# Folded projection weights, a rotated score row and new engine orders in an attention and FFN block

### What is the reference?

```python
def block(x, Wq, bq, Wk, bk, Wv, bv, Wo, bo, w_gate, w_up, w_down):   # x: (2, 1024, 128)
    xn = layernorm(x)
    Q, K, V = xn @ Wq + bq, xn @ Wk + bk, xn @ Wv + bv
    raw = Q @ K.T / sqrt(128)                       # per batch, 1024 x 1024
    w_attn = softmax(where(causal, -inf, raw)) @ V
    Kc, Vc = mean of K, V over groups of 4 keys     # 256 keys
    c_attn = softmax(Q @ Kc.T / sqrt(128)) @ Vc
    sparse = zeros, with the 64 largest of each row of raw in their places
    s_attn = softmax(sparse) @ V                    # the zeros take part
    attn = (w_attn + c_attn + s_attn) / 3 @ Wo + bo
    ffn = (silu(xn @ (w_gate/127).T) * (xn @ (w_up/127).T)) @ (w_down/127).T   # hidden 384, int weights
    return x + attn + ffn
```

### Which lines change?

- Weights are handed over transposed. A constant column (layer-normalised rows sum to zero) lets `D*W + (b - sum W)` act on `xn + 1` and give `xn @ W + b`, so the biases go into the weights. `Wq·Wk^T` and `Wv·Wo` are multiplied once (`w_fold`). Each chunk has one projection `u`; the keys, and the input of V·Wo, are `xn + 1` (`x1T`). The FFN weights need no transposes. The keys' second moment needs one product per batch instead of three, and one compressed array serves K and V.
- Each score row starts in SBUF at its diagonal tile (rotated), with 128 extra columns; the masked diagonal is made from PSUM into those columns, so the causal row is one contiguous stretch and the sparse selection's row stays unmasked. Both row maxima come from one stage (`norms`), right after the evacuation.
- The layer-norm and threshold chains of GpSimd shrink to one power each, the rest is on VectorE. `ratios` is one instruction and a separate `scale_comp`.
- `near`, `pick`, `raw`, `evac` and `attend` are split into smaller stages; rings: compressed scores 7 to 5, signs 4 to 5, sparse probabilities 4 to 5. All four order strings and the order of the stores are new.

```diff
+            def w_aug_():                                   # VectorE
+                chain(v.tensor_reduce(w_rest[:, 0, :], w_in[:, 0:3, :], AX_X, ALU.add))
+                chain(v.tensor_tensor(w_rest[:, 1, :], b_in[:, :], w_rest[:, 0, :], ALU.subtract))
+                for i in range(3):
+                    v.tensor_scalar(w_aug[:, i, :], w_in[:, i, :], float(D), w_rest[:, 1, i:i + 1], ALU.mult,
+                                    ALU.add).then_inc(w_aug_ready, 1)
+            def w_fold(n):                                  # TensorE
+                lhsT, rhs = (w_aug[:, 0, :], w_aug[:, 1, :]) if n == 0 else (w_aug[:, 2, :], w_in[:, 3, :])
+                mm(bank("w_fold", n)[:, 0:D], lhsT, rhs, start=True, stop=True).then_inc(fill_sem("w_fold", n), 1)
-            def project(name, i, c):                        # TensorE, for Q, K and V
-                mm(bank(name, c)[:, :], w_in[:, i, :], xnT[:, c * CW:(c + 1) * CW], start=True,
-                   stop=True).then_inc(fill_sem(name, c), 1)
+            def u(c):
+                mm(bank("u", c)[:, :], w_qk[:, :], x1T[:, c * CW:(c + 1) * CW], start=True,
+                   stop=True).then_inc(fill_sem("u", c), 1)
...
-            def ffn_weights(n):
-                for j in range(NH):
-                    last = turned(bank("ffn_weights", n)[:, j * P:(j + 1) * P], src)
...
-            def ln(c):                                      # GpSimd, six steps
+            def ln_pow(c):
+                g.tensor_tensor(rstd[:, c * CT:(c + 1) * CT], ln_tmp[:, 0, :], half_pow[:, 0, :],
+                                ALU.pow).then_inc(rstd_ready, 1)
-            def guess(c):                                   # GpSimd, eight steps
+            def dev_pow(c):
+                g.tensor_tensor(dev[:, 1, :], dev[:, 0, :], half_pow[:, 1, :], ALU.pow).then_inc(dev_ready, 1)
...
+            def evac(t, h):                                 # VectorE
+                for n, (a, b) in enumerate(pieces(t)):
+                    at = (a - cut) % S
+                    ins = v.tensor_scalar(row[:, at:at + b - a], score_bank[h][:, a - h * HALF:b - h * HALF], 0.0,
+                                          None, ALU.add, ALU.max, accum_out=maxes[:, r, 1 + n:2 + n])
+                    if a <= cut < b:
+                        ins = v.tensor_tensor_reduce(out=row[:, S:S + P], in0=score_bank[h][:, d:d + P],
+                                                     in1=causal[:, :], scale=1.0, scalar=MASKED, op0=ALU.add,
+                                                     op1=ALU.max, accum_out=maxes[:, r, 0:1])
...
-            def mask(t):
-                diag = scores[:, t % XR, w - P:w]
-                dve.wait_ge(sparse_ready, t + 1)
-                chain(v.tensor_tensor_reduce(out=diag, in0=diag, in1=causal[:, :], scale=1.0, scalar=MASKED,
-                                             op0=ALU.add, op1=ALU.max, accum_out=maxes[:, r, 0:1]))
...
                 if which == 0:
-                    a_(p_causal[:, t % 3, 0:w], scores[:, t % XR, 0:w], ACT.Exp, bias=nmax[:, r, 0:1],
+                    a_(p_causal[:, t % CAR, 0:w], scores[:, t % XR, S + P - w:S + P], ACT.Exp, bias=nmax[:, r, 0:1],
                        accum_out=zsum[:, r, 0:1]).then_inc(exp_causal, 1)
```

More of the change, by code:

```diff
@@ L20 @@
 LOWEST = -3.4e38
+GROUPS = (2, 2, 2, 2, 2, 2, 2, 2)
+STORE_ORDER = (1, 0, 3, 2, 4, 5, 7, 9, 6, 10, 8, 11, 13, 12, 15, 14)
 TENSOR_ORDER = """
[L37 to L50, removed]
@@ L51 @@
-turn,14,1@4 turn,15,1@3 turn,14,2@0 attend,13@1 turn,14,0@4 turn,15,2@0 turn,15,0@1 attend,14@3
-attend,15@4
+warm_up w_fold,0@0 xnT,0@1 u,0@2 raw,0,0 xnT,1@3 moment,0@4 w_fold,1@0 raw,0,1 cq,0@2 raw,1,0 muvar,0@1
+u,1@4 raw,1,1 raw,2,0 raw_comp,0 vo,1@3 raw,2,1 raw,3,0 raw,3,1 up,0,0@0 raw_comp,1 xnT,2@2 raw_comp,2
+gate,0,0@1 raw,4,0 raw_comp,3 up,0,1@4 vco,0@3 gate,0,1@0 raw,4,1 cq,1@4 up,0,2@3 check,0@4 raw_comp,4
+muvar,1@1 raw,5,0 gate,0,2@4 vo,0@1 turn,0,1@2 up,1,0@0 raw,5,1 turn,0,2@1 turn,1,1@3 raw,6,0 turn,0,0@2
@@ new lines @@
+attend,0@1 raw_comp,5 turn,1,2@3 attend_part,0,0 raw,6,1 xnT,3@2 turn,1,0@3 attend_part,0,1 vo,3@2
+gate,1,0@3 raw,7,0 moment,1@4 u,3@2 raw,7,1 raw_comp,6 attend,1@0 attend_part,1,0 check,1@4 attend_part,1,1
+up,1,1@4 raw_comp,7 u,2@2 down,0@4 raw,8,0 turn,2,0@2 turn,2,2@4 turn,3,0@0 cq,3@2 turn,2,1@4 turn,3,1@0
+raw,8,1 raw_comp,8 turn,3,2@1 gate,1,1@4 attend,3@1 vco,1@3 attend_part,3,0 muvar,3@2 up,1,2@3
+attend_part,3,1 gate,1,2@0 check,2@2 raw,9,1 raw,9,0 attend,2@3 vo,2@2 attend_part,2,0 raw_comp,9
@@ new lines @@
+turn,12,2@3 turn,13,1@1 turn,12,0@2 turn,13,2@0 turn,13,0@1 attend,13@0 attend,12@2 attend_part,13,0
+attend_part,12,0 check,7@3 down,2@1 attend_part,13,1 attend_part,12,1 turn,14,1@3 turn,14,2@4 turn,14,0@1
+turn,15,1@0 turn,15,2@2 turn,15,0@4 attend,15@2 attend,14@1 attend_part,15,0 attend_part,15,1
+attend_part,14,0 attend_part,14,1
+"""
+VECTOR_ORDER = """
+consts2 consts ln_stats,0 w_aug ln_apply,0 ln_stats,1 ln_apply,1 ln_stats,2 evac,0,0 moment,0 kbar,0 cq,0
+evac,0,1 muvar,0 norms,0 evac,1,0 guess,0 evac,1,1 evac,2,0 ln_stats,3 evac,2,1 evac_comp,0 norms,1
@@ new lines @@
+ln_apply,2 evac_comp,1 evac,3,1 evac,3,0 sides,0 evac_comp,2 flip,0 flip,1 aims,0 near,0 near,1 closest,0
+evac_comp,3 closest,1 cq,1 pick,0 hidden,0,0 verdict,0 evac,4,0 norms,2 muvar,1 sparse,0 hidden,0,1 sums,0
+evac,4,1 evac,5,0 sides,1 evac_comp,4 sums,1 evac,5,1 aims,1 flip,2 guess,1 ln_apply,3 flip,3 near,2 near,3
+norms,3 hidden,0,2 evac,6,0 evac,6,1 closest,2 evac_comp,5 closest,3 norms,4 pick,1 moment,1 norms,5 kbar,1
+evac_comp,6 verdict,1 sides,2 sparse,1 flip,4 evac,7,0 sums,2 evac,7,1 down_add,0 sums,3 finish,1
@@ new lines @@
+evac_comp,7 aims,2 flip,5 near,4 norms,6 closest,4 finish,0 near,5 hidden,1,0 cq,3 closest,5 evac,8,1
+muvar,3 pick,2 evac,8,0 evac_comp,8 norms,7 verdict,2 guess,3 sparse,2 sides,3 sums,4 finish,3 hidden,1,1
+evac,9,0 sums,5 finish,2 evac,9,1 aims,3 flip,6 flip,7 near,6 near,7 evac,10,0 hidden,1,2 cq,2 closest,6
+closest,7 evac,10,1 pick,3 evac,11,0 evac_comp,9 verdict,3 norms,8 sparse,3 sides,4 norms,9 sums,6 aims,4
+norms,10 down_add,1 sums,7 flip,8 flip,9 finish,4 finish,5 evac_comp,10 near,8 near,9 closest,8 closest,9
@@ new lines @@
+muvar,2 pick,4 evac,11,1 verdict,4 sparse,4 hidden,3,0 sums,8 evac,12,0 guess,2 norms,11 sums,9 evac,12,1
+hidden,3,1 hidden,3,2 evac,13,0 sides,5 flip,10 flip,11 near,10 near,11 closest,10 closest,11 aims,5
+norms,12 pick,5 finish,7 evac_comp,11 verdict,5 sparse,5 evac,13,1 evac_comp,12 sums,10 evac,14,0 down_add,3
+evac_comp,13 finish,9 evac,14,1 norms,13 finish,6 sums,11 evac,15,0 evac,15,1 sides,6 flip,12 flip,13
+near,12 aims,6 closest,12 near,13 closest,13 pick,6 hidden,2,0 verdict,6 sparse,6 sides,7 finish,10
@@ L53 @@
+evac_comp,14 norms,14 finish,8 sums,12 aims,7 flip,14 flip,15 near,14 sums,13 evac_comp,15 hidden,2,1
+norms,15 hidden,2,2 near,15 closest,14 closest,15 pick,7 verdict,7 sparse,7 sums,14 finish,11 down_add,2
+finish,13 sums,15 finish,12 finish,15 finish,14
 """
 SCALAR_ORDER = """
-xnT,0 K,0 xnT,1 V,0 K,1 Q,0 Q,1 V,1 softmax,0,1 vo,0 count,0,0 count,0,1 count,1,0 count,0,2 count,1,1
-count,2,0 count,2,1 count,1,2 xnT,2 xnT,3 count,0,3 K,2 K,3 count,0,4 count,1,3 ffn_weights,0
-ffn_weights,1 count,0,5 count,1,4 count,0,6 count,2,2 count,2,3 up,0,0 V,2 up,0,1 V,3 softmax,0,0
@@ L58 @@
[L58 to L62, removed]
@@ L73 @@
[L73 to L80, removed]
@@ L81 @@
[L81 to L85, removed]
@@ L86 @@
-pick,6 finish,7 sums,10 down_add,3 verdict,6 mask,11 sparse,6 down_add,2 sums,11 mask,12 mask,13 finish,8
-near,7 sums,12 pick,7 finish,9 sums,13 verdict,7 sparse,7 finish,10 finish,11 mask,14 mask,15 sums,14
-finish,12 sums,15 finish,13 finish,14 finish,15
+w_fold,0 x1T,0 u,0 x1T,1 xnT,0 xnT,1 w_fold,1 u,1 count,0,0 count,0,1 count,1,0 count,1,1 count,0,2
+count,2,0 count,2,1 gate,0,0 x1T,2 softmax,0,1 vo,1 up,0,0 count,1,2 gate,0,1 up,0,1 count,0,3 vco,0
+softmax,1,1 softmax,0,0 count,1,3 count,2,2 softmax,1,0 xnT,2 count,2,3 softmax,2,0 softmax,0,2 softmax,1,2
@@ L89 @@
+softmax,15,2 turned,14,2 turned,15,2 turned,14,0 turned,15,0 turned,15,1 turned,14,1
 """
 GPSIMD_ORDER = """
[L91 to L100, removed]
+consts ln_pow,0 xn16,0 ln_pow,1 xn16,1 u16,0 ln_pow,2 compress,0 compress,1 dev_pow,0 dequant,0 xb,0
@@ L320, in attention_ffn_block, with group, group_rows, cut_of @@
         stored = sem("stored")
-        def row_tile(t):
-            p = t // 2 if t < NT - TB else (2 * NT - TB) // 2 - 1 - t // 2
-            return 2 * p + t % 2
+        STARTS = [sum(GROUPS[:g]) for g in range(len(GROUPS))]
+        NG0 = STARTS.index(TB)
+        assert sum(GROUPS) == NT
+        ROWS = []
+        for g, n in enumerate(GROUPS):
+            first = STARTS[g] if g < NG0 else NT - (STARTS[g] - TB) - n
+            ROWS += range(first, first + n)
+        def row_tile(t):
+            return ROWS[t]
+        def group(g):
```

(130 more changed lines are left out.)

561 lines of the change are left out of this document (285 added, 276 removed).

### What does the profiler show before the change?

The page is one execution under the profiler, slowest core; times in us unless marked ns, Lnnn a source line. Parts: engine busy times, 40 slices in busy tenths (PEclk is TensorE's granted clock), DMA queues, the critical chain, the costliest instruction groups (busy, mean ns, idle before and its releaser), DMA issues.

```text
span 196.5 us, 3787 instructions
## 1 busy us (share of the span) xinstructions
PE 174.1 (89%) x1067; PEld 129.1 (66%) x1067; DVE 150.9 (77%) x521; ACT 142.9 (73%) x294; POOL 107.1 (55%) x205
## 2 busy tenths in 40 slices
PE   6599998859854998989599779999999999999995
PEld 6335554415332446866287379797786999999994
DVE  3474899986799799699998968498998948966301
ACT  2154299696999195999879595978979879666840
POOL 2767587887758677686059872554433821130400
PEclk9999999987999589999999969999999999999999
DMA  4620000000000000000000000000000000000100
GB/s 134 180 88 2 3 2 0 0 2 2 0 0 0 5 0 2 0 5 15 13 0 5 15 0 13 3 2 13 17 17 0 2 17 2 13 17 2 42 17 27
DMA packets 6538, 3.30 MB, mean 17 GB/s; under 512 B 880, under 2 KB 6512, under 8 KB 6512
## 3 DMA queue, kind: packets, MB, share of 16 engines
q1 hardware_dynamic: 6512, 3.02, 5.3%
HBM read 1.97 MB, written 1.05 MB: 15 GB/s over the span
## 4 chain that ended last, share of the span: by engine, by line
PE 52%; DVE 16%; POOL 13%; issue 10%; ACT 6%; DMA 1%; ACTq 0%; DVEq 0%; POOLq 0%
PE work L708 15%; PE work L694 8%; PE work L646 7%; PE work L692 7%; PE work L661 4%; PE score L610 4%; PE work L562 3%; ACT sg_skip L767 3%; PE work L540 2%; POOL nslope L457 2%; POOL nthr L470 2%; DVE scores L904 2%; POOL thr_tmp L455 2%; DMA x_in<-L_attn_x_dram 1%; POOL hid L519 1%
## 5 line engine op out<-in xcount | busy, mean ns | idle before, releaser
L767 ACT ACTIVATE sg_skip<-scores,nthr 128x1024 bf16<-128x1024 f32 x32 | 36.6, 1147 | 7.5 <-POOL nthr_off L464 7.1
L798 ACT ACTIVATE pT<-work 128x512 f32<-128x512 f32 (+1 forms) x48 | 23.6, 524 | 14.9 <-PE work L694 8.4
L708 PE MATMUL work<-vo,pT 128*128 128x128 f32 x256 | 32.0, 279 | 0.0
L692 PE MATMUL work<-ident,p_sparse 128*128 128x128 f32 x128 | 28.2, 277 | 4.1 <-ACT up_sb L812 2.9
L610 PE MATMUL score<-kT,qT 128*128 128x512 f32 x64 | 30.3, 596 | 0.5 <-DVE scores L904 0.5
L708 PEld LDWEIGHTS work<-vo,pT 128*128 128x128 f32 x256 | 30.7, 197 | 0.0
L694 PE MATMUL work<-ratio_diag,p_causal 128*128 128x128 f32 x144 | 25.3, 277 | 0.0
L482 POOL TENSOR_SCALAR ratio<-zinv,zsum 128x2 f32<-128x2 f32 x16 | 4.5, 280 | 37.9 <-DVE zinv L1039 37.8
L904 DVE TENSOR_SCALAR_CACHE_REDUCE scores<-score 128x512 f32<-128x512 f32 (+3 forms) x44 | 22.2, 540 | 3.7 <-PE score L610 3.5
L694 PEld LDWEIGHTS work<-ratio_diag,p_causal 128*128 128x128 f32 x144 | 21.9, 192 | 0.9 <-issue 0.9
L1002 DVE SCALAR_TENSOR_TENSOR p_sparse<-scores,tau 128x1024 f32<-128x1024 f32 x16 | 20.0, 1289 | 2.4 <-issue 2.4
(11 more groups left out here) (141 smaller groups left out, 373.1 us busy)
## 6 DMA issues: line engine op xcount, KB each, us to landing
...
```

Source lines behind the costliest of these rows:

```text
L692: last = mm(dst, p_sparse[:, t % 4, keys], ident[:], start=True, stop=not shared, is_transpose=True)
L708: last = mm(bank("attend", t)[:, 0:D], pT[:, t % 2, k * P:(k + 1) * P], v, start=(k == TB), stop=(k == TB - 1))
L767: a_(dst, scores[:, t % XR, :], ACT.Sign, bias=nthr[:, r, row_tile(t):row_tile(t) + 1], scale=1.0, accum_out=signs[:, r, row_tile(t):row_t ...
L798: a_(pT[:, t % 2, n * CT * P:n * CT * P + w], bank("turn", t, n)[:, 0:w], ACT.Copy).then_inc(drain_sem("turn", t, n), 1)
```

### How fast was the old version?

| what | value |
|---|---|
| time, median of 3 | 198.7 us (198.45 to 198.87) |
| the profiled execution | 198.24 us, span 196.5 us |
| mean granted TensorE clock | 0.965 |
| TensorE matmul busy | 174.1 us (89%), 1067 instructions |
| VectorE busy | 150.9 us (77%), 521 instructions |
| ScalarE busy | 142.9 us (73%), 294 instructions |
| GpSimd busy | 107.1 us (55%), 205 instructions |
| chain that ended last, by engine | PE 52%, DVE 16%, POOL 13%, issue 10%, ACT 6% |

### Faster or slower?

Faster: a run takes 8.1% less time than it did.

The kernel after takes 182.2 us (181.27 to 182.78) beside 198.57 us for the kernel before on the same chip; the ratio is 0.919, 95% interval 0.912 to 0.925. That is 16.4 us less. The forecast was 186.7 us, 12.0 us less.

The account below looks back on a forecast made before the run. The prediction took TensorE to bound the kernel's second half and nothing the first. From 198.7 us it took 10 for TensorE's work and 3 at the start, and gave back 1: 186.7 us, range 179.5 to 194.

Parts of the forecast that it names:

- TensorE loses about 10 us of work: On TensorE: projections lose about 8 us, FFN weight transposes 1.6, moment products 0.9; folding adds 0.5; about 10 us go.
- each microsecond removed is one off the end: In TensorE's full stretches, its remaining queue being in-order work, the about 10 us removed shorten the time one for one.
- 3 us from the start: Before the first threshold: one projection for three and single GpSimd powers, against loading and folding weights, save 3 us.
- ScalarE and VectorE near 139 and 151 us: Busy time of these two engines over the kernel: VectorE stays near 151 us and ScalarE near 139 us.
- GpSimd lose some 15 us off the path: Busy time of GpSimd: it falls by some 15 us, off the path.
- gave back 1 us: Diagonal from PSUM holds score banks about 0.3 us longer in 16 tiles; new orders turn work into waits: 1 us added.
- engines wait less for the mask: VectorE and ScalarE wait less for the mask, which need not follow the sparse selection; no size given.
- The rival, VectorE as the binding queue: In the middle VectorE binds, TensorE idles 14 us more there, time 200.7 us; chance of a slower kernel 0.06.

### Why was the forecast on the right side, and where its steps failed?

The time fell by 16.4 us, from 198.6 to 182.2 (ratio 0.919), and the main cause is the new order of the engines' queues, which leans on the new structure. The new stages run in the old orders took 1.013 of the time of the kernel before, in the new orders 0.919: a difference of 0.094, or 18.7 us (17.0 us by the medians as they stand, 16.0 us by the two traces). With the old orders TensorE had 167.2 us of work, as with the new ones and 7.0 less than before, but idled 29.5 us, where the kernel before idled 22.4 and the kernel after 13.7; the removed work alone bought nothing. The orders bought it by taking a finished tile on sooner. The first pair's threshold was found at 41.55 us before and 40.91 us after, but TensorE first transposed its probabilities at 60.27 us and now does at 47.90 us, and the idle time of 40 to 120 us went from 14.2 to 1.7 us.

Point by point:

- The forecast said that TensorE loses about 10 us of work and that each microsecond removed is one off the end. This is the step that failed, in its size and in its rule. TensorE's busy time fell by 7.1 us. The records went as counted, but the eight that were left of the projections took 743 ns each in place of 608, so that the projections went from 12.0 to 5.2 us and not to 4. Several products of both kernels ran at half clock, not the same ones: the 64 records of the scores took 34.4 us in place of 30.3, two of them at the start and more near 43 us, while stretches at half clock such as 65 to 70 us of the kernel before went away, which brought the FFN's `up` products from 15.7 to 12.4 us. And the rule held only in part: with sixteen projection records and nine transposes put back, the kernel took 2.7 us more by its median and 5.2 by the ratio, not the 8 to 9 that were estimated for them at full clock; in the old orders the removal gave nothing at all. A full queue from 120 us on does not show that work taken out ahead of 120 us comes off the end. It does so only if less work is left at 120 us than before.
- The forecast took 3 us from the start. The first count of ScalarE, which waits for the first threshold, came at 23.48 us in place of 24.64, 1.2 us earlier. One projection in place of three did bring the first score forward by 3.4 us (in the kernel before twelve projection records stood ahead of it, not six), but it also left gaps between TensorE's early products, and after them the granted clock fell to 0.50, the lower of its two levels, 1.2 GHz, from 12 to 16 us; before it was 1.00 throughout the first 40 us. With seven products of the identity put into those gaps the clock of 10 to 20 us was 1.00, the first count came at 21.78 us, and the kernel took 0.909 of the time of before in place of 0.919, 2.0 us less by the ratio and 4.1 by the medians. The Trainium skill ("TensorE: Matmul & The Clock Gate", Part 1, What's actually happening) says that "the default state is throttled, and activity releases the throttle". The traces agree: the first two score records took 2.05 us at the lower level, and 1.10 us with the gaps filled.
- The forecast left ScalarE and VectorE near 139 and 151 us and let GpSimd lose some 15 us off the path. They are 139.4 and 149.4 us; GpSimd lost 24.3 us. It was not all off the path: with the two long chains back on GpSimd the kernel took 0.9 us more by its median and 3.1 by the ratio.
- The forecast gave back 1 us for the diagonal read from PSUM, which holds a bank 0.3 us longer, and for removed work that new orders turn into waits. The diagonal costs 284 ns from PSUM and 278 ns from SBUF before, and no wait for a score bank came of it that the trace shows in the middle. The sign for the orders was wrong: 12.5 us of TensorE's waits went out of the middle, the largest term of all, and the forecast had added one microsecond there.
- The forecast named, without a price, that engines wait less for the mask. With the causal softmax held back behind the sparse selection and the sparse softmax, the kernel took 8.0 us more by the ratio; the spans differ by 6.6 us, of which 1.3 lie in the first 20 us, long ahead of the first softmax moved.

So the side and the range were right, but the sum of 12 us less came near 16.4 partly by luck: an overrated term stood in for one that was missing. The forecast was made of 10 us of TensorE's work and 2 us of everything else; the spans have 7.1 us of TensorE's work and 8.7 us of idle time, all of that out of the middle. The rival, VectorE as the binding queue, did not come: its busy share is 83%, and TensorE waits for it 1.1 us at the check of the search, where with the new stages in the old orders it waits 9.5 us. In the old orders, then, the rival's mechanism was at work.

What stays open is which of the four strings does most, and whether the split of raw scores, evacuation and attention products is needed for it; no run took them apart. The old stages were not run in new orders, so how much the orders would give without the new structure is not known. The old orders for the new stages are one translation among many: mending two of its places gave 5.5 us, and its first count still comes at 27.52 us, 2.9 later than before. The terms do not add up either: the orders, the held-back softmax and the work put back were each measured from a different base, and overlap.
